# Sorted columns split 96 and 352, VectorE one set ahead of its adds, TensorE's sort columns behind a set's four pairs

**Profiler page.** The page is one execution under the profiler, slowest core; times in us unless marked ns, Lnnn a source line. Parts: engine busy times, 40 slices in busy tenths (PEclk is TensorE's granted clock), DMA queues, the critical chain, the costliest instruction groups (busy, mean ns, idle before and its releaser), DMA issues.

```text
span 5562.2 us, 87099 instructions
## 1 busy us (share of the span) xinstructions
PE 3959.8 (71%) x21884; PEld 2621.4 (47%) x21885; DVE 3095.8 (56%) x8575; ACT 1680.3 (30%) x2884; POOL 3962.6 (71%) x4121
## 2 busy tenths in 40 slices
PE   0000096569999999999867676665778888888870
PEld 0000044545555555555555555554545555555650
DVE  7789878972332333323366666664744444444448
ACT  4886471002222222222211111110334434333330
POOL 2777777777777777777477777777777777777770
PEclk9999996568999999999988878887688898988875
DMA  8232425720000000000033333335021111111126
GB/s 290 51 56 52 123 49 126 194 74 7 7 11 7 7 7 6 10 6 6 27 103 103 103 102 104 103 103 111 2 27 28 28 32 28 30 30 30 30 53 217
DMA packets 498007, 345.16 MB, mean 62 GB/s; under 512 B 369848, under 2 KB 417358, under 8 KB 495598
## 3 DMA queue, kind: packets, MB, share of 16 engines
q0 software_dynamic: 144768, 148.57, 12.4%
q1 hardware_dynamic: 303416, 114.45, 8.2%
q10 hardware_dynamic: 49718, 81.13, 4.5%
HBM read 233.46 MB, written 109.57 MB: 62 GB/s over the span
## 4 chain that ended last, share of the span: by engine, by line
PE 37%; issue 18%; POOL 18%; DVE 15%; DMA 6%; ACT 3%; DVEq 1%; ACTq 1%; POOLq 0%; SPq 0%
PE psum L1918 14%; POOL rD L850 9%; PE psum L1932 9%; POOL rH L838 6%; PE psum L1854 4%; PE psum L2007 4%; DMA rH<-xl,mring 3%; POOL rec L814 3%; DMA rD<-gat,mring 2%; DVE rO L1170 2%; PE psum L2081 2%; DVE rX L997 1%; ACT rB L1624 1%; DVE rS L1169 1%; DVE rX L1600 1%
## 5 line engine op out<-in xcount | busy, mean ns | idle before, releaser
L814 POOL DMA_INDIRECT rec<-pring,iring x1422 | 1366.9, 961 | 439.2 <-issue 439.2
L850 POOL DMA_INDIRECT rD<-gat,mring x1072 | 1019.3, 951 | 349.5 <-issue 338.3
L838 POOL DMA_INDIRECT rH<-xl,mring x832 | 800.5, 962 | 327.2 <-issue 298.0
L814 POOL DMA_INDIRECT rec<-rD,iring x782 | 773.1, 989 | 342.7 <-issue 237.4
L2007 PE MATMUL psum<-rO,rH 128*128 128x128 f32 x3328 | 544.3, 332 | 336.0 <-DMA rH<-xl,mring 274.2
L2007 PEld LDWEIGHTS psum<-rO,rH 128*128 128x128 f32 x3328 | 504.9, 240 | 380.8 <-issue 245.9
L1228 DVE SCALAR_TENSOR_TENSOR rX<-psum,gate,rX 128x256 f32 (+1 forms) x416 | 181.2, 479 | 782.7 <-PE psum L1932 777.0
L1707 ACT ACTIVATE rH<-psum,bnf 128x512 f32<-128x512 f32 x416 | 323.7, 778 | 879.3 <-PE psum L1918 879.3
L1331 DVE TENSOR_TENSOR rB<-rB,psum 128x256 f32 x832 | 350.6, 421 | 344.3 <-PE psum L2007 232.8
L2081 PE MATMUL psum<-rB,rS 128*128 x832 | 482.0, 720 | 4.4 <-issue 4.4
L2089 PE MATMUL psum<-rS,rH 128*128 128x256 f32 x1664 | 421.1, 410 | 3.1 <-DVE ham L1466 3.0
(11 more groups left out here) (311 smaller groups left out, 6968.3 us busy)
## 6 DMA issues: line engine op xcount, KB each, us to landing
rec<-rB SPq DMA_DIRECT2D x60, 528.0 KB, 14.8
rS<-rec ACTq DMA_DIRECT2D x120, 264.0 KB
rB<-experts_out SPq DMA_DIRECT2D x13, 2048.0 KB, 10.5
rD<-in_edge_attr SPq DMA_DIRECT2D x45, 544.0 KB
rec<-pring,iring POOLq DMA_INDIRECT x1422
rD<-gat,mring POOLq DMA_INDIRECT x1072
rH<-xl,mring POOLq DMA_INDIRECT x832
experts_out<-ham ACTq DMA_DIRECT2D x52, 256.0 KB
```

The source lines that it names most:

```text
L814: pool.indirect_dma_start(into, bass.IndirectOffsetOnAxis(ap=iring[:, s, c:c + 1], axis=0), record, None).then_inc(s_sc[s], 16)
L838: pool.indirect_dma_start(rows1[:, s * SC + c, :], None, xl_d[:], bass.IndirectOffsetOnAxis(ap=mring[:, s, c * R1:c * R1 + 1], axis=0)).th ...
L850: pool.indirect_dma_start(r2[:, s, c * GW:(c + 1) * GW], None, gat_d[:], bass.IndirectOffsetOnAxis(ap=mring[:, s, c * R2:c * R2 + 1], axis ...
```

**Timings so far.**

| | before |
|---|---|
| median of 3 runs | 5562.64 us (5559.17 to 5563.71) |
| profiled execution, its own time | 5563.95 us |
| its span | 5562.2 us |
| TensorE busy | 3959.8 us (71%) |
| VectorE busy | 3095.8 us (56%) |
| GpSimd busy | 3962.6 us (71%) |
| early sort on TensorE | 685.7 to 864.0 us |
| dense layers begin | about 1229 us |
| gathers of the convolution (L838) | 2773.8 to about 3847 us |

**Computes.**

```python
# layer 1: MLP on x joined with the mean of edge_attr by src; layer 2: eight experts, dense
# layer 3
support = x @ hamilton
msgs = edge_weight[:, None] * support[edge_src]
out = jax.ops.segment_sum(msgs, edge_dst, num_segments=N)
...
return jnp.tanh(out)
# layer 4, over 131072 edges: attention by destination, then a gated mixture of four experts
ee = jnp.exp(e - e_max[dst])
denom = jax.ops.segment_sum(ee, dst, num_segments=M)
alpha = ee / (denom[dst] + 1e-16)
agg = jax.ops.segment_sum(h[src] * alpha[:, :, None], dst, num_segments=M)
```

**Patch.** SORTED and SORTED_LATER go from 6 and 6 to 3 and 11, so 96 columns are sorted early and 352 in the convolution, 8 a turn in 44 turns; 576 instead of 640 columns of the last graph are scattered, all 64 fewer of them before the convolution. VectorE's convolution is split into make_onehots1 and add_sums1: it makes the one-hots of the next set, and the sort's operands, before it adds the sums of the set before. TensorE multiplies the sort's columns of a set behind its four pairs, where it had one column after every second pair.

```diff
@@ -113,7 +113,7 @@
     STARTS = [sum(PARTS[:q]) for q in range(len(PARTS) + 1)]
     part_chunks = [-(-((c * P + NB * (P - 1)) // P) // (SETS * SC)) * SETS * SC for c in PARTS]
     CH0 = [sum(part_chunks[:q]) for q in range(len(PARTS) + 1)]
-    SORTED, SORTED_LATER = 6, 6
+    SORTED, SORTED_LATER = 3, 11
     assert STARTS[-1] == g0.cols
     BYDVE = 28
     assert g1.buckets == g2.buckets == NB and NB % MR == 0 and BYDVE % 2 == 0
@@ -128,7 +128,7 @@
     SORT_A, SORT_C = SORTED * 2 * g2.stage, SORTED_LATER * 2 * g2.stage
     SORT = SORT_A + SORT_C
     KEPT = g2.cols - SORT
-    PER_TURN = 4
+    PER_TURN = 8
     SORT_TURNS = SORT_C // PER_TURN
     assert SORT_C % PER_TURN == 0 and SORT_TURNS < C1 and PER_TURN % 2 == 0
     FILL = [2 * SC, 64, 16]
@@ -1307,35 +1307,45 @@
             signal(s_szero)
             v.wait_ge(s_ssb, 16)
 
-            def convolution(i, sorting):
-
-                for s in range(2):
-                    v.wait_ge(s_m1[s], past(i, 16, 16))
-                    v.wait_ge(s_mm1[s], past(i, SC, FREE))
-                    record = mring[:, s, :].bitcast(F32)
-                    for c in range(SC):
-                        v.tensor_scalar(oh[:, s * SC + c, :], iota[:], record[:, c * R1 + 1:c * R1 + 2], record[:, c * R1 + 2:c * R1 + 3], ALU.is_equal, ALU.mult).then_inc(s_oh1[s], 1)
-                for s in range(2):
-                    if sorting:
-                        for j in range(s * (PER_TURN // 2), (s + 1) * (PER_TURN // 2)):
-                            u = past(i, PER_TURN, j)
-                            place_onehots(at16c, where16c, iota16c, pos_c, chunk_c, j % SR, bass.ds(u, 1), u + (SORT_A + SR + 1))
-                    _, at = nc.values_load_multi_w_load_instructions(off1[:, bass.ds(past(i, 2 * SC, s * SC), SC)], engines=DVE_ONLY, min_val=0, max_val=(TILES - 1) * P, skip_runtime_bounds_check_because=CLAMPED)
-                    for c in range(SC):
-                        p_ = s * (SC // 2) + c // 2
-                        if c % 2 == 0:
-                            v.wait_ge(s_mm1[s], past(i, SC, c + 2 + FREE))
-                        own()
-                        a = big[:, :, bass.ds(at[c], P)]
-                        sums_ = bank[4 + p_ % 4][:, (c % 2) * KD * P:(c % 2 + 1) * KD * P].rearrange("p (k n) -> p k n", k=KD)
-                        d.add(v.tensor_tensor(a, a, sums_, ALU.add))
-                        if c % 2:
-                            signal(s_pair)
-
-            with v.Fori(0, SORT_TURNS) as i:
-                d.enter(i, 2 * SC)
-                convolution((i, 0), True)
-            d.leave(SORT_TURNS)
+            def make_onehots1(i, s, sorting):
+
+                v.wait_ge(s_m1[s], past(i, 16, 16))
+                v.wait_ge(s_mm1[s], past(i, SC, FREE))
+                record = mring[:, s, :].bitcast(F32)
+                for c in range(SC):
+                    v.tensor_scalar(oh[:, s * SC + c, :], iota[:], record[:, c * R1 + 1:c * R1 + 2], record[:, c * R1 + 2:c * R1 + 3], ALU.is_equal, ALU.mult).then_inc(s_oh1[s], 1)
+                if sorting:
+                    for j in range(s * (PER_TURN // 2), (s + 1) * (PER_TURN // 2)):
+                        u = past(i, PER_TURN, j)
+                        place_onehots(at16c, where16c, iota16c, pos_c, chunk_c, j % SR, bass.ds(u, 1), u + (SORT_A + SR + 1))
+
+            def add_sums1(i, s):
+
+                _, at = nc.values_load_multi_w_load_instructions(off1[:, bass.ds(past(i, 2 * SC, s * SC), SC)], engines=DVE_ONLY, min_val=0, max_val=(TILES - 1) * P, skip_runtime_bounds_check_because=CLAMPED)
+                for c in range(SC):
+                    if c % 2 == 0:
+                        v.wait_ge(s_mm1[s], past(i, SC, c + 2 + FREE))
+                    own()
+                    a = big[:, :, bass.ds(at[c], P)]
+                    sums_ = bank[4 + c // 2][:, (c % 2) * KD * P:(c % 2 + 1) * KD * P].rearrange("p (k n) -> p k n", k=KD)
+                    d.add(v.tensor_tensor(a, a, sums_, ALU.add))
+                    if c % 2:
+                        signal(s_pair)
+
+            def convolution(i, last, sorting):
+
+                d.enter(i[0], 2 * SC)
+                make_onehots1(i, 0, sorting)
+                add_sums1(last, 1)
+                make_onehots1(i, 1, sorting)
+                add_sums1(i, 0)
+
+            make_onehots1((None, 0), 0, True)
+            make_onehots1((None, 0), 1, True)
+            add_sums1((None, 0), 0)
+            with v.Fori(0, SORT_TURNS - 1) as i:
+                convolution((i, 1), (i, 0), True)
+            d.leave(SORT_TURNS - 1)
 
             v.wait_ge(s_smm, SORT + 2 * SR)
             v.wait_ge(s_tab, 16)
@@ -1353,9 +1363,10 @@
             d.add(v.tensor_tensor(from_, from_, hi_i, ALU.add))
             signal(s_merged)
             with v.Fori(0, C1 - SORT_TURNS) as i:
-                d.enter(i, 2 * SC)
-                convolution((i, SORT_TURNS), False)
+                convolution((i, SORT_TURNS), (i, SORT_TURNS - 1), False)
             d.leave(C1 - SORT_TURNS)
+            add_sums1((None, C1 - 1), 1)
+            own()
 
 
             with v.Fori(0, GROUPS - 1) as i:
@@ -2006,8 +2017,8 @@
                             at = (c % 2) * KD * P + k * P
                             mm = pe.matmul(bank[4 + p_ % 4][:, at:at + P], rows1[:, s * SC + c, k * P:(k + 1) * P], oh[:, s * SC + c, :], start=True, stop=True)
                         mm.then_inc(s_mm1[s], 1)
-                        if sorting and (c + 1) % (2 * SC // PER_TURN) == 0:
-                            j = s * (PER_TURN // 2) + c // (2 * SC // PER_TURN)
+                    if sorting:
+                        for j in range(s * (PER_TURN // 2), (s + 1) * (PER_TURN // 2)):
                             place_column(high16c, low16c, where16c, j % SR, past(i, 2 * PER_TURN, 2 * SORT_A + 2 * j + 2))
 
             with pe.Fori(0, SORT_TURNS) as i:
```

**Estimate beforehand.** GpSimd's gathers were taken to bound the convolution until a TensorE-VectorE cycle slows them: 5562 us before, plus 150 over 88 sets, less 10 up front, with a somewhat better clock, gave 5690 us, range 5605 to 5755.

**After the run.**

| | before | after |
|---|---|---|
| median | 5562.18 us (4 runs) | 5660.58 us (5657.41 to 5662.97, 4 runs) |
| span of the profiled execution | 5562.2 us | 5660.3 us |
| dense layers' first large products start | 1229.1 us | 1219.5 us |
| first gather of the convolution | 2773.8 us | 2763.1 us |
| last gather of the convolution | 3850.8 us | 3948.4 us |

What follows compares the result with a forecast made beforehand.

Steps and rivals of the forecast that it cites:

- GpSimd bounds the convolution before: Convolution: GpSimd's gathers follow one another at 1.29 us each, 10.3 us per set of eight; TensorE and VectorE keep up.
- what is lost there reaches the end: Convolution: the gathers wait for the cycle, and everything behind them is a chain through GpSimd, so the loss arrives at the end.
- The cycle closes: Convolution loop: with a ring of four, VectorE and TensorE wait for each other every set, 12.1 us, or 11 at full clock.
- four columns on TensorE: Convolution, per set: TensorE multiplies four sort columns behind the set's pairs, at 1.24 us each, 5.0 us.
- VectorE's last column: Convolution, per set: VectorE builds the last sort column once TensorE frees its slot, 0.7 us with its release.
- the adds: Convolution, per set: VectorE adds four pairs only after building the next set's columns, at 0.97 + 0.32 us each, 5.1 us.
- TensorE's last pair: Convolution, per set: TensorE's last pair of products needs VectorE's adds and precedes the next columns, 1.3 us.
- The size: Convolution: 12.0 us a set against GpSimd's 10.3, 150 us over 88 sets; 60 us at 11 a set.
- The sum: Whole kernel: 5562 + 150 - 10, with the clock somewhat better, gives 5690 us.
- a better clock: TensorE's clock was expected somewhat better than in the profile rows, bringing the summed terms to 5690 us.
- The front: Before the convolution: 96 fewer sort columns return at most some 10 us; the dense part still waits for the first graph's last scatter.
- The other side: Convolution: TensorE gets full clock, ring waits overlap, GpSimd still sets 10.2 us a set: about 5545 us; faster had chance 0.10.

**Why the prediction was right, and which term was too large.**

The main cause of the 98 us is a cycle between TensorE and VectorE in the third layer's convolution, which closes because the sort operands have a ring of four slots and a set of eight gathered chunks uses all four. The cycle lasts 11.2 to 11.8 us a set, where GpSimd alone needs about 10.2. With eight operand slots and nothing else changed, the kernel took 5556.5 us instead of 5660.6.

- **GpSimd bounds the convolution before, and what is lost there reaches the end.** The prediction said both. From the first gather to the last, 108 us were lost. Behind the last gather the kernel takes as long as before (1711.9 us against 1711.4), so the 108 us reached the end less the 11 us won in front: 98 us.
- **The cycle closes.** The prediction named four columns on TensorE, VectorE's last column, the adds, and TensorE's last pair. The trace has them in that order. Three changes open or shorten the cycle: with more slots the loss is gone (5556.5 us); with half the column products left out it is gone (5550.2 us); with the columns between the pairs, so that the adds overlap them, it is nearly gone (5569.6 us). With one of VectorE's two operands of a column cut to an eighth the loss stays (5662.5 us), since VectorE builds at TensorE's pace. The adds and the last pair were not shortened by themselves.
- **The size.** The prediction put the cycle at 12.0 us a set, 1.7 above GpSimd's 10.3, which made 150 us over 88 sets. Measured were 11.5 a set and 100 us. The mis-sized term is TensorE's: a column was taken at 1.24 us, its mean at a granted clock of 0.81, and it took 335.8 x 6 / 2112 = 0.95 us, with the clock at 1.00 in the columns of both sets shown. Four columns were 3.8 us and not 5.0. From the last add to the next columns, where 1.3 us was put in for the last pair, it took 1.1 in one set and 1.7 in the other. The other way, VectorE's last column up to its first add was put at 0.7 us and took 1.2 to 1.3; the adds were about 5.1 us as forecast.
- **A term left out.** The end of the sort isn't in the prediction's sum. VectorE waits there for TensorE's last columns with a set not yet added, and that one turn took 29.9 us, where no turn of the kernel before took more than 22.5: some 7 us.
- **The sum.** The terms give 5702 us, and the prediction took 12 off for a better clock. So 5690 us stood 29 us above the measured 5660.6, inside the range. That it came so near is in part luck: TensorE's columns were put 1.2 us too long a set, VectorE's last column 0.5 to 0.6 too short, and the 7 us at the end of the sort were missing.
- **The clock.** From 3000 to 3700 us TensorE's longest wait was 6.5 us before, for gathered rows, and 2.4 us after, and the granted clock of that stretch rose from 0.82 to 0.93 between its levels of 1.2 and 2.4 GHz. The clock doesn't explain the loss, since the slower kernel had the higher one. The Trainium skill, "TensorE: Matmul & The Clock Gate", Part 1, says that the default state is throttled and activity releases the throttle. The trace agrees: TensorE was busy 531.0 of the 700 us after and 487.5 before.
- **The front.** At most 10 us were expected back from the shorter early sort: the first gather came 10.7 us earlier. The last scatter of the first graph came 5.2 us earlier (1120.71 to 1115.53), and the copying and clearing of banks, which stood behind it before, was already done. Most of the 90 us by which the copy came sooner became VectorE's wait of 84.83 us for records. The 64 scatters that were saved lengthened GpSimd's wait for the dense layers from 49.8 to 125.8 us, as forecast.
- **The other side.** The prediction's other case, in which the waits overlap, GpSimd keeps the pace and some 5545 us result, didn't come with this kernel. Eight operand slots come near it: 5556.5 us, a ratio of 0.9982 to before (0.9968 to 0.9997).
- **Which part of the change costs it.** The split of 96 and 352 columns alone, in the old order, took 5691.3 us, and the new orders alone, with 192 and 192, took 5560.7 us. So the loss needs four columns a set. VectorE's head start by itself takes most of it back: with the head start and the columns between the pairs the kernel took 5569.6 us. The columns behind the pairs then cost 91 us again.

**What to carry to other kernels.**

When work is moved into a loop that another engine bounds, sum not only each engine's busy time but each cycle of semaphores: here TensorE was busy 76% and VectorE 72% of a stretch of the loop (531.0 and 503.5 of 700 us), and the gathers of the loop still took 10% longer. Count how many slots a ring has against how many one batch uses. With four slots and four columns a batch the consumer's whole batch must end before the producer can go on, and everything the producer has queued behind it (here the adds) waits in line. Twice the slots, or the consumer's uses spread among its other work, takes the cycle apart.

**What the runs showed of the hardware.**

TensorE's clock in the same loop depends on how the waits fall: 0.82 before, 0.93 in the change, 0.92 with eight slots, 0.98 with the columns between the pairs and 0.85 with half of the columns' products left out, all from 3000 to 3700 us. In the kernel with the columns between the pairs, six column products took 1.07 us in some places and 1.99 in others:

```profile
3506.85 1.53 PE L2018 MATMUL psum<-rO,rH 128*128 128x128 f32 x8 [4.24 <-DMA rH<-xl,mring]
...
3508.17 1.99 PE L1865 MATMUL psum<-rS 128*128 128x512 f16 x6
...
3511.37 1.07 PE L1865 MATMUL psum<-rS 128*128 128x512 f16 x6
```

The slow six stand behind a wait of 4.24 us for gathered rows; the granted clock was 0.62 from 3506.80 to 3511.30 and 1.00 from 3511.30 to 3524.00. With half of the column products left out, TensorE's clock was lower, and what was left ran slower: the busy time of the pairs' products was 573.7 us, against 538.2 in the change.

With VectorE's sort columns in the convolution raised from 192 to 352, a gather of GpSimd took 967 ns on average against 962. With one operand of each column cut from 1072 to 128 elements it took 948 ns (788.7 us for 832), and none took 1.2 to 1.35 us, where 11 did in the change and 13 before. So VectorE's wide 16-bit writes lengthen gathers beside them, and that isn't where the 98 us went: without them the kernel took 5662.5 us. The Trainium skill, "DMA: Bandwidth & Descriptors", SWDGE vs HWDGE vs iDMA, says that VectorE locks GpSimd out of the memory of its descriptor rings in a 2-port mode. The longer gathers fit that, but no run here shows that this lock is the reason.
